# Two graph layers on eight cores: degrees due three units ahead of a phase's end, transposed x asked for earlier, diagonals two units ahead

## The chip, the cores and the metric

The kernel runs on the 8 cores of one Trainium2 chip. Every core does the same program on its own rolled copy of the inputs, and no core waits for another. The time of a run is that of the slowest core, in microseconds (us). TensorE is called PE here, VectorE DVE, ScalarE ACT, GpSimd POOL, and SyncE SP; SP issues every DMA of the kernel, in the order of its program.

## What is computed

Two graph layers over 4096 nodes with 256 features and a 4096 x 4096 matrix `adj`, each followed by a residual sum and a layer norm:

```python
deg = jnp.sum(adj, axis=1)
dinv = (deg + 1.0) ** (-0.5)
aug = dinv[:, None] * (adj + jnp.eye(n)) * dinv[None, :]
x = layernorm(x + relu(aug @ x @ weight))
...
x = layernorm(x + sigmoid(attn_a * x_a + attn_b * x_b))
```

In the second layer `x_a` is a masked softmax of additive scores times `x @ W_sa`, and `x_b` is `adj @ (x @ W_gcnb) + b_gcnb`. The change touches the first layer alone: the degrees, `dinv`, and the product `aug @ (x @ weight)`.

## The kernel before

The 4096 rows of a core's product are cut into 32 tiles of 128 nodes (the contraction side) and 8 chunks of 512 rows (the result side). The first layer goes through seven **phases**, in each of which a few tiles (4, 4, 4, 4, 4, 4 and 8 of them) are the stationary operand of PE. A tile can be used once its row of degrees is known, because it is scaled by `dinv`; that is why the work is staged so. The work of a phase is a list of **units**, numbered 0 to 135 over the whole kernel (phase 0 begins at unit 2, phase 1 at 18, phase 2 at 35, phase 3 at 52, phase 4 at 69, phase 5 at 86, phase 6 at 104). A unit of kind L is a block of two tiles by one chunk. Its numbers come in three passes, since fp32 is made of a high and a low part:

- `load_block` (L447 to L467): SP asks for the block, 512 KB, into one of six places of `raw`. It first waits until the unit that held the place has been split by DVE (`lo_ready`) and, where its columns are summed, summed by POOL (`sums_done`). Blocks of chunk 0 stay on the chip from the start and are not loaded.
- `high` (L1032): ACT writes `part_hi`. It waits for the block, and for PE to have used the unit six places back.
- `low` (L725): DVE writes `part_lo`, the rest of the block after `part_hi`.
- `unit` (L569): PE runs 12 matmuls, three (`part_hi` with `sta_hi`, `part_lo` with `sta_hi`, `part_hi` with `sta_lo`) for each tile and half. After the last unit of a chunk DVE adds the bank to `agg` (`keep`, L739).

Units of kind Y are the product `x @ weight` for the four tiles of the next phase. They read the transposed x, which SP asks for in `load_xt` (L445) into `nodes`; a place of `nodes` first holds a chunk-0 block that stays, so the load waits until that block has been split.

**Degrees.** For the tiles of the next phase the sum of a row of `adj` is put together from three sources: ACT sums pieces of rows that SP loads (`load_row` L436, `row_sum` L1017, four places, so a piece is asked for only when the piece four before it has been summed); POOL adds the columns of blocks that go by (`left_sum`, L1163) and PE turns these sums by small matmuls into a column (`left_degrees`, L603 and L606). DVE adds them up (`degrees`, L759 and L762), POOL takes the power -0.5 (`roots`, L1172), ACT scales and rounds the four tiles into `sta_hi` (`stationary_high`, L1041), and DVE writes the rest into `sta_lo` (`stationary_low`, L770). PE begins the next phase when all of that phase's `sta_lo` is there. POOL also adds 1 to the diagonal of a **diagonal unit** (`diagonal`, L1150), and ACT's `high` of such a unit waits for it. In phase 1 the diagonal units are the last two, 33 and 34; in phase 2 they are 48 and 49, which two more units follow.

**The order** is not found at run time: each engine walks through the same list of units and does a step where a number says so. `AHEADS[k]` says how many units before the end of phase k the degrees for phase k+1 are due: DVE does `degrees` after the unit that is so far from the end, POOL does `roots` one unit later in its own walk, PE does `left_degrees` two units before, and the pieces of rows are spread evenly over the units up to there (`phase_steps`). `STA_HIGH` and `STA_LOW` say for each value of `AHEADS` at which of the last units the two halves of `sta_hi` and the four quarters of `sta_lo` are written. `XT_AT` is the place in a phase where SP asks for the transposed x of the next one. In POOL's walk, a diagonal unit is served ahead of the `left_sum` of the unit before it.

```python
AHEADS = [3, 4, 5, 5, 5, 5]
STA_LOW = {3: (1, 1, 1, 1), 4: (2, 1, 1, 1), 5: (3, 2, 1, 1)}
...
if u.n == START[k + 1] - AHEADS[k]:
    degrees(k + 1)
```

## Time and profile before

| | us |
|---|---|
| median of 3 runs | 574.82 (573.85 to 590.57) |
| the profiled execution's own time | 574.63 |
| its span (core 7, the slowest) | 572.8 |
| spans of the eight cores | 562.4 to 572.8 |
| PE busy, core 7 | 520.2 (91% of the span) |
| DVE busy | 434.7 (76%) |
| ACT busy | 312.4 (55%) |
| POOL busy | 251.3 (44%) |

The profile is of one execution, on the slowest core. The execution took 1.8 us more than that core's span; that part lies before the first and behind the last instruction. A row of the timeline gives the start, the duration, the engine, the line, the operation, what it writes and reads, how often, and in brackets the idle time before it with what ended it. A busy share says little here: in the first 220 us the limits change from stage to stage, and what counts is which wait PE has, and what was late for it.

### The profile page before, as it was taken

The numbers are of one execution on the slowest core, as the hardware profiler recorded it, in microseconds if no ns is written. First come the engines' busy times: TensorE is split into PE (matmuls) and PEld (weight loads), VectorE is DVE, ScalarE is ACT, GpSimd is POOL, SyncE is SP. The second block draws the span as 40 slices with busy tenths as digits, with TensorE's granted clock in tenths as the row PEclk, the third lists the DMA queues.
The fourth block names the chain that finished last, engine by engine and source line by source line (L and its number), as shares of the span: only waits on it lengthen the run. The fifth ranks groups of instructions, "written<-read, shape, count | busy, mean of one in ns | idle before, by whom it ended". The sixth has DMA issues, their size and how long they took to land.

```text
span 572.8 us, 6778 instructions; the slowest of 8 cores (562.4 to 572.8 us)
## 1 busy us (share of the span) xinstructions
PE 520.2 (91%) x2378; PEld 432.2 (75%) x2378; DVE 434.7 (76%) x585; ACT 312.4 (55%) x425; POOL 251.3 (44%) x197
## 2 busy tenths in 40 slices
PE   2739898999699979999999999999899999989894
PEld 2737677788588858888888898888688877868683
DVE  2764458866877898689688858579989998898845
ACT  2107667475745655484374556346775395848511
POOL 0200667869969956489162200025330715408001
PEclk9757999999989989999999999999999999989898
DMA  8996999899389829795585926974254271310000
GB/s 206 351 311 191 301 318 321 287 263 360 124 251 340 277 70 338 229 359 188 166 302 165 364 100 252 338 257 157 75 220 153 96 258 73 148 73 2 1 1 37
DMA packets 31107, 119.15 MB, mean 208 GB/s; under 512 B 4064, under 2 KB 5088, under 8 KB 27488
## 3 DMA queue, kind: packets, MB, share of 16 engines
q1 hardware_dynamic: 31072, 118.71, 61.4%
q8 instruction: 19, 0.31, 0.2%
q14 instruction: 16, 0.13, 0.1%
HBM read 118.17 MB, written 0.52 MB: 207 GB/s over the span
## 4 chain that ended last, share of the span: by engine, by line
PE 42%; POOLq 18%; issue 18%; DVE 8%; POOL 7%; DMA 2%; ACT 2%; SPq 1%; DVEq 1%; ACTq 0%
PE bank_l L569 19%; PE bank_a L569 17%; POOLq L1167 10%; POOLq L1165 7%; POOL deg_left L1180 3%; DVE part_lo L725 3%; DMA raw<-in_blocks 2%; PE bank_e L646 2%; PE bank_e L569 2%; DVE agg L844 2%; DVE agg L739 1%; DVE sta_lo L770 1%; SPq L477 1%; POOL rstd L1194 1%; PE bank_t L663 1%
## 5 line engine op out<-in xcount | busy, mean ns | idle before, releaser
L725 DVE TENSOR_TENSOR part_lo<-raw,part_hi 128x1024 fp32r<-128x1024 f32 (+1 forms) x110 | 180.6, 1656 | 49.5 <-ACT part_hi L1032 48.9
L1032 ACT ACTIVATE part_hi<-raw 128x1024 fp32r<-128x1024 f32 (+1 forms) x110 | 135.5, 1243 | 102.0 <-POOL raw L1150 35.6
L1163 POOL TENSOR_TENSOR deg_left<-deg_left,raw 128x512 f32<-128x512 f32 x88 | 151.5, 1722 | 44.8 <-DMA raw<-in_blocks 34.4
L569 PE MATMUL bank_l<-part_hi,sta_hi 128*128 128x512 f32 x288 | 117.0, 407 | 13.6 <-DVE part_lo L725 11.1
L569 PE MATMUL bank_a<-part_hi,sta_hi 128*128 128x512 f32 x272 | 108.9, 401 | 8.3 <-DVE part_lo L725 8.2
L569 PE MATMUL bank_l<-part_lo,sta_hi 128*128 128x512 f32 x288 | 115.6, 402 | 0.0
L569 PE MATMUL bank_l<-part_hi,sta_lo 128*128 128x512 f32 x288 | 114.9, 400 | 0.0
L569 PE MATMUL bank_a<-part_lo,sta_hi 128*128 128x512 f32 x272 | 107.3, 394 | 0.0
L569 PE MATMUL bank_a<-part_hi,sta_lo 128*128 128x512 f32 x272 | 107.0, 394 | 0.0
L1180 POOL TENSOR_TENSOR deg_left<-deg_left,nodes 128x256 f32<-128x256 f32 x32 | 31.8, 1023 | 106.7 <-ACT deg_left L1059 106.7
L569 PEld LDWEIGHTS bank_l<-part_hi,sta_hi 128*128 128x128 f32 x288 | 56.0, 195 | 27.6 <-issue 11.7
L1017 ACT ACTIVATE pieces<-pieces 128x1024 f32<-128x1024 f32 (+1 forms) x64 | 62.0, 969 | 14.5 <-DMA pieces<-in_rows 14.5
L569 PEld LDWEIGHTS bank_a<-part_hi,sta_hi 128*128 128x128 f32 x272 | 51.8, 190 | 21.8 <-DVE part_lo L725 6.3
L569 PEld LDWEIGHTS bank_l<-part_hi,sta_lo 128*128 128x128 f32 x288 | 56.2, 195 | 12.3
L569 PEld LDWEIGHTS bank_l<-part_lo,sta_hi 128*128 128x128 f32 x288 | 56.3, 196 | 11.5
L569 PEld LDWEIGHTS bank_a<-part_hi,sta_lo 128*128 128x128 f32 x272 | 51.9, 191 | 11.2
L569 PEld LDWEIGHTS bank_a<-part_lo,sta_hi 128*128 128x128 f32 x272 | 51.9, 191 | 10.4
L739 DVE TENSOR_TENSOR agg<-bank_l,agg 128x512 f32<-128x512 f32 x52 | 34.0, 682 | 11.6 <-PE bank_l L569 11.1
L739 DVE TENSOR_TENSOR agg<-bank_a,agg 128x512 f32<-128x512 f32 x42 | 28.3, 686 | 15.6 <-PE bank_a L569 15.5
L1172 POOL TENSOR_TENSOR dinv<-degp,half 128x4 f32<-128x4 f32 (+1 forms) x7 | 10.5, 1500 | 66.5 <-DVE degp L762 47.4
L1150 POOL TENSOR_TENSOR raw<-raw,eye_sb 128x128 f32<-128x128 f32 x32 | 23.9, 768 | 32.9 <-DMA raw<-in_blocks 31.8
L569 PE MATMUL bank_e<-part_hi,sta_hi 128*128 128x512 f32 x80 | 32.6, 407 | 2.1 <-DVE part_lo L725 2.1
(145 smaller groups left out, 676.9 us busy)
## 6 DMA issues: line engine op xcount, KB each, us to landing
raw<-in_blocks SPq DMA_DIRECT2D x90, 512.0 KB, 8.8
pieces<-in_rows SPq DMA_DIRECT2D x52, 512.0 KB, 9.4
raw<-in_blocks SPq DMA_DIRECT2D x16, 1024.0 KB, 6.5
raw<-in_own SPq DMA_DIRECT2D x8, 1024.0 KB, 5.0
nodes<-in_xt SPq DMA_DIRECT2D x6, 512.0 KB, 6.6
nodes<-in_blocks SPq DMA_DIRECT2D x6, 512.0 KB, 15.5
pieces<-in_rows SPq DMA_DIRECT2D x12, 256.0 KB, 9.3
stay<-in_blocks SPq DMA_DIRECT2D x4, 512.0 KB, 18.6
```

The source lines that it names most:

```text
L569: ins = pe.matmul(banks[h][:], sta[:, s, h * P:(h + 1) * P], mov[:, cols], start=first and n == 0, stop=last and n == len(order) - 1)
L646: ins = pe.matmul(banks_of(u)[j // 2][:, (j % 2) * D:(j % 2 + 1) * D], sta[:, at], mov[:, h, :], start=h == 0 and m == 0, stop=h == H - 1 ...
L725: dve.tensor_tensor(part(part_lo, u), source(u), part(part_hi, u).bitcast(F32), ALU.subtract).then_inc(lo_ready, 1)
L739: dve.tensor_tensor(agg[:, u.i, h, :], banks[h][:], agg[:, u.i, h, :], ALU.add).then_inc(kept[h], 1)
L844: dve.tensor_tensor(start_sum, source(first) if s.done == 2 else start_sum, source(s), ALU.add).then_inc(dve_summed, 1 + (s.done == 2))
L1017: act.activation(piece, piece, ACT.Copy, accum_out=deg_parts[:, st, w:w + 1]).then_inc(row_done, 1)
L1032: act.activation(part(part_hi, u), source(u), ACT.Copy).then_inc(hi_ready, 1)
L1150: ins = pool.tensor_tensor(square, square, eye_sb[:], ALU.add)
L1163: ins = pool.tensor_tensor(to, p, q, ALU.add)
L1165: pool.drain()
L1167: pool.drain()
L1180: pool.tensor_tensor(val[:, r, :], val[:, r, :], nodes[:, RT * c + r, :], ALU.add).then_inc(added, 1)
```

## The change

Degrees for the next phase are due three units ahead of the end in phases 0, 1 and 2 (3, 4 and 5 units before); with that value all of `sta_hi` and all of `sta_lo` are written behind the last unit of the phase. The transposed x is asked for at a place of its own in each phase, and the load waits only for those blocks that lie in its own place of `nodes`. POOL serves a diagonal unit two units ahead in its walk, not one.

```diff
-XT_AT = 6
+XT_AT = {0: 0, 1: 6, 2: 2, 3: 2, 4: 2, 5: 6}
...
-AHEADS = [3, 4, 5, 5, 5, 5]
-STA_HIGH = {3: (1, 1), 4: (2, 1), 5: (3, 2)}
-STA_LOW = {3: (1, 1, 1, 1), 4: (2, 1, 1, 1), 5: (3, 2, 1, 1)}
+AHEADS = [3, 3, 3, 5, 5, 5]
+STA_HIGH = {3: (1, 1), 5: (3, 2)}
+STA_LOW = {3: (1, 1, 1, 1), 5: (3, 2, 1, 1)}
...
                         if k > 0:
-                            sp.wait_ge(lo_ready, max(u.n for u in UNITS if u.kind == "L" and u.stays and u.k <= min(k, 3)) + 1)
+                            sp.wait_ge(lo_ready, max(u.n for u in UNITS if u.kind == "L" and u.stays and u.tiles[0] < min(16, z // 2)) + 1)
...
-                    if what == "unit" and step.n == START[k] + XT_AT:
+                    if what == "unit" and k < LAST and step.n == START[k] + XT_AT[k]:
                         load_xt(k)
...
-                    for soon in UNITS[u.n + 1:u.n + 2]:
+                    for soon in UNITS[u.n + 2:u.n + 3]:
                         if soon.diagonal and 0 < soon.n - START[0] - 1 and soon.k < LAST:
                             diagonal(soon)
                             pool.drain()
```

Three places show how the instructions move. On DVE, at the end of phase 1, before (the first row is the split of unit 31, `degp` is the degrees, `sta_lo` the stationary operand of phase 2, and the last row is the sum of chunk 3 out of its bank):

```order
L725 TENSOR_TENSOR part_lo<-raw,part_hi 128x1024
L759 TENSOR_REDUCE degp<-deg_parts 128x4
L762 TENSOR_TENSOR degp<-degp,bank_t 128x4
L725 TENSOR_TENSOR part_lo<-raw,part_hi 128x1024
L739 TENSOR_TENSOR agg<-bank_a,agg 128x512 x2
L725 TENSOR_TENSOR part_lo<-raw,part_hi 128x1024
L770 SCALAR_TENSOR_TENSOR sta_lo<-nodes,dinv,sta_hi 128x256
L725 TENSOR_TENSOR part_lo<-raw,part_hi 128x1024
L770 SCALAR_TENSOR_TENSOR sta_lo<-nodes,dinv,sta_hi 128x256 x3
L739 TENSOR_TENSOR agg<-bank_l,agg 128x512 x2
```

and in the changed kernel (the first row is units 31 and 32, the last is units 35 and 36 of phase 2):

```order
L725 TENSOR_TENSOR part_lo<-raw,part_hi 128x1024 x2
L739 TENSOR_TENSOR agg<-bank_a,agg 128x512 x2
L759 TENSOR_REDUCE degp<-deg_parts 128x4
L762 TENSOR_TENSOR degp<-degp,bank_t 128x4
L725 TENSOR_TENSOR part_lo<-raw,part_hi 128x1024 x2
L770 SCALAR_TENSOR_TENSOR sta_lo<-nodes,dinv,sta_hi 128x256 x4
L739 TENSOR_TENSOR agg<-bank_l,agg 128x512 x2
L725 TENSOR_TENSOR part_lo<-nodes,part_hi 128x1024 x2
```

The degrees stand one unit later, and the four `sta_lo` stand together behind the split of unit 34.

On POOL, at the same place, before (the first row ends with the sum of unit 31; then the diagonal of 33, the power for phase 2, the sum of 32, and the diagonal of 34):

```order
L1163 TENSOR_TENSOR deg_left<-deg_left,raw 128x512 x20
L1150 TENSOR_TENSOR raw<-raw,eye_sb 128x128 x2
L1172 TENSOR_TENSOR dinv<-degp,half 128x4
L1163 TENSOR_TENSOR deg_left<-deg_left,raw 128x512 x2
L1150 TENSOR_TENSOR raw<-raw,eye_sb 128x128 x2
```

and in the changed kernel (the first row ends with the sum of unit 30):

```order
L1163 TENSOR_TENSOR deg_left<-deg_left,raw 128x512 x18
L1150 TENSOR_TENSOR raw<-raw,eye_sb 128x128 x2
L1163 TENSOR_TENSOR deg_left<-deg_left,raw 128x512 x2
L1150 TENSOR_TENSOR raw<-raw,eye_sb 128x128 x2
L1163 TENSOR_TENSOR deg_left<-deg_left,raw 128x512 x2
L1172 TENSOR_TENSOR dinv<-degp,half 128x4
```

Each diagonal has moved ahead of one more sum, and the power behind one more sum.

On SP, from the end of phase 1 into phase 2, before (the first row is the loads of units 30 to 34; then two pieces of rows for phase 3, the load of unit 37, and so on):

```order
L467 DMA raw<-in_blocks 128x1024 [waits sums_done,lo_ready] x5
L436 DMA pieces<-in_rows 128x1024 [waits row_done] x2
L467 DMA raw<-in_blocks 128x1024 [waits sums_done,lo_ready]
L436 DMA pieces<-in_rows 128x512 [waits row_done]
...
L436 DMA pieces<-in_rows 128x512 [waits row_done]
L445 DMA nodes<-in_xt 128x1024 [waits lo_ready]
L467 DMA raw<-in_blocks 128x1024 [waits lo_ready]
```

and in the changed kernel (the first row is units 31 to 34):

```order
L467 DMA raw<-in_blocks 128x1024 [waits sums_done,lo_ready] x4
L436 DMA pieces<-in_rows 128x1024 [waits row_done] x2
L445 DMA nodes<-in_xt 128x1024 [waits lo_ready]
L467 DMA raw<-in_blocks 128x1024 [waits sums_done,lo_ready]
L436 DMA pieces<-in_rows 128x512 [waits row_done]
```

The load of transposed x has moved from ahead of unit 41's block to ahead of unit 37's. Ahead of this stretch, in phase 1, one piece of rows fewer stands before each block from unit 25 on; unit 28's block now comes ahead of the piece that came ahead of it.

## Rows read from the trace of the kernel before

**Rows 1.** Span and granted TensorE clock of two cores

```profile
core 2: 570.5 us, clock 0.954
...
core 7: 572.8 us, clock 0.951
```

**Rows 2.** Timeline of PE, core 7: first matmuls of units 18, 34, 35, 37, 51, 52

```profile
100.91 0.47 PE L569 MATMUL bank_l<-part_hi,sta_hi 128*128 128x512 f32 x1 [1.96 <-DVE part_lo L725]
...
149.31 0.50 PE L569 MATMUL bank_a<-part_hi,sta_hi 128*128 128x512 f32 x1 [0.77 <-DVE part_lo L725]
...
155.99 0.77 PE L569 MATMUL bank_l<-part_hi,sta_hi 128*128 128x512 f32 x1 [3.67 <-DVE part_lo L725]
...
164.39 0.39 PE L569 MATMUL bank_a<-part_hi,sta_hi 128*128 128x512 f32 x1
...
204.57 0.50 PE L569 MATMUL bank_a<-part_hi,sta_hi 128*128 128x512 f32 x1 [0.69 <-DVE part_lo L725]
...
209.84 0.73 PE L569 MATMUL bank_l<-part_hi,sta_hi 128*128 128x512 f32 x1 [2.25 <-DVE part_lo L725]
```

**Rows 3.** Chain that ended last: units 52 and 53, then 56 and 57

```profile
209.84 7.33 PE bank_l L569 x24
...
222.61 5.44 PE bank_l L569 x24
```

**Rows 4.** Windows (us, busy and count of PE, PEld, DVE, ACT, POOL, clock, DMA share, GB/s)

```profile
155.99:164.56 8.57, 8.57 (x25) 6.80 (x26) 7.36 (x6) 3.73 (x8) 5.29 (x3) 0.64 0.54 161
```

**Rows 5.** Timeline of DVE, core 7, end of phase 1

```profile
137.53 0.16 DVE L762 TENSOR_TENSOR degp<-degp,bank_t 128x4 f32<-128x4 f32 x1 [0.88 <-PE bank_t L606]
...
142.18 2.35 DVE L725 TENSOR_TENSOR part_lo<-raw,part_hi 128x1024 fp32r<-128x1024 f32 x1 [1.07 <-ACT part_hi L1032]
144.45 1.51 DVE L770 SCALAR_TENSOR_TENSOR sta_lo<-nodes,dinv,sta_hi 128x256 fp32r<-128x256 f32 x1
147.89 1.36 DVE L725 TENSOR_TENSOR part_lo<-raw,part_hi 128x1024 fp32r<-128x1024 f32 x1 [1.93 <-ACT part_hi L1032]
149.18 4.38 DVE L770 SCALAR_TENSOR_TENSOR sta_lo<-nodes,dinv,sta_hi 128x256 fp32r<-128x256 f32 x3
153.48 1.27 DVE L739 TENSOR_TENSOR agg<-bank_l,agg 128x512 f32<-128x512 f32 x2
154.68 3.43 DVE L725 TENSOR_TENSOR part_lo<-nodes,part_hi 128x1024 fp32r<-128x1024 f32 x2
```

**Rows 6.** Operations on sta_lo over the whole kernel (ns, min/median/max)

```profile
L770 DVE SCALAR_TENSOR_TENSOR sta_lo<-nodes,dinv,sta_hi x32: 471/717/1532, 43.8 to 353.4; 128x256 fp32r<-128x256 f32 x32
```

**Rows 7.** Timeline of POOL, core 7: sums of units 28 and 31, then the tail of phase 1

```profile
124.23 3.53 POOL L1163 TENSOR_TENSOR deg_left<-deg_left,raw 128x512 f32<-128x512 f32 x2 [3.00 <-DMA raw<-in_blocks]
...
135.55 4.42 POOL L1163 TENSOR_TENSOR deg_left<-deg_left,raw 128x512 f32<-128x512 f32 x2 [0.16 <-issue]
140.12 0.88 POOL L1150 TENSOR_TENSOR raw<-raw,eye_sb 128x128 f32<-128x128 f32 x2 [0.16 <-issue]
141.16 1.02 POOL L1172 TENSOR_TENSOR dinv<-degp,half 128x4 f32<-128x4 f32 x1 [0.16 <-issue]
142.15 3.52 POOL L1163 TENSOR_TENSOR deg_left<-deg_left,raw 128x512 f32<-128x512 f32 x2
```

**Rows 8.** Waits of the whole kernel (us in total, times, longest)

```profile
ACT part_hi L1032 <- POOL raw L1150: 35.6, 7, 9.6
```

**Rows 9.** Waits in SP's queue (us in total, times, longest)

```profile
SPq L445 <- DVE part_lo L725: 22.1, 3, 13.5
```

**Rows 10.** Timeline of SP, core 7: a piece of rows in phase 1, transposed x in phase 2

```profile
115.56 0.33 SPq L436 DMA_DIRECT2D pieces<-in_rows  x1
...
158.14 0.33 SPq L445 DMA_DIRECT2D nodes<-in_xt  x1
```

**Rows 11.** The page: DMA in 40 slices of 14.3 us, and the blocks' time to landing

```profile
GB/s 206 351 311 191 301 318 321 287 263 360 124 251 340 277 70 338 229 359 188 166 302 165 364 100 252 338 257 157 75 220 153 96 258 73 148 73 2 1 1 37
...
raw<-in_blocks SPq DMA_DIRECT2D x90, 512.0 KB, 8.8
```

## The prediction

> **What bounds the kernel now.** I read the list of cores first [rows 1]: core 7 ends last, at 572.8 us, core 2 next, at 570.5, so the time is that of core 7 until it has lost more than 2.3 us against the others. Then PE's timeline on core 7. From the first unit on PE has a matmul nearly all the time; what can be won is what PE waits for and what it then runs slowly. The reader is to see in [rows 2] that the large waits stand where a phase begins: 1.96 us before unit 18, 0.77 before unit 34 and 3.67 before unit 35, 0.69 before unit 51 and 2.25 before unit 52, each ended by DVE's `part_lo`. A second cost hides behind the wait. Units 35 and 36 begin at 155.99 and unit 37 at 164.39, so the two take 8.40 us, while two units take 5.44 at full clock [rows 2, 3]; the clock granted in that stretch is 0.64 [rows 4], between the levels of 1.2 and 2.4 GHz, after a wait in which PE did nothing for 3.67 us. Units 52 and 53 take 7.33 [rows 3].
>
> So the two phase ends that the change touches cost:
> - end of phase 1: 0.77 + 3.67 idle, and 8.40 - 5.44 = 2.96 of slow clock: 7.40 us;
> - end of phase 2: 0.69 + 2.25 idle, and 7.33 - 5.44 = 1.89 of slow clock: 4.83 us.
>
> Together 12.23 us is the most that the change can win there. The end of phase 0 has three units' distance already and keeps its 1.96.
>
> Next I read what was late. On DVE [rows 5] the split of unit 33 waits 1.07 us and that of unit 34 waits 1.93 for ACT's `part_hi`; between them stands one `sta_lo`, behind them three more, then the chunk's sum, and only then the split of unit 35, from 154.68. ACT in turn waited for POOL's diagonals (seven waits, 35.6 us in the whole kernel [rows 8]), and POOL was in a row of sums: that of unit 31 to 139.97, then the diagonal of 33, the power, the sum of 32 [rows 7]. So POOL's order decides over ACT, ACT over DVE, and DVE over PE.
>
> **The change part by part.** *Diagonals two ahead.* Unit 33's diagonal goes ahead of the sum of 31, and unit 34's ahead of the sum of 32. That is the same work in another order: two diagonals of 0.88 us; a sum costs up to 4.42 [rows 7]. ACT's waits for units 33 and 34 shrink by a sum each, so their splits are done before DVE needs its time for `sta_lo`. The 0.77 before unit 34 goes.
>
> *Degrees three ahead.* In phase 1 they go one unit later, in phase 2 two. DVE's degrees of phase 2 follow PE's small matmuls, which move one unit back, 5.44 / 2 = 2.72 us: from 137.53 + 0.16 = 137.69 to 140.41 [rows 3, 5]. From there DVE has in a row, by distances between starts in [rows 5]: the splits of 33 and 34, 2.27 (142.18 to 144.45) and 1.29 (147.89 to 149.18); four `sta_lo` at (153.48 - 149.18) / 3 = 1.43, so 5.73; the chunk's sum, 1.20; and the split of 35, which I take as 1.22, half a microsecond under the mean of the two in the row of 3.43, since the first of a pair is the quicker of them. The sum is 11.7, so unit 35 is split at 152.1. PE could begin it at 149.31 - 0.77 + 2.72 = 151.3 [rows 2]. A wait of 0.8 us stays of 4.44, and it is too short for the slow clock behind it: 0.69 and 0.77 are followed by single matmuls of 0.50, 3.67 by 0.77 [rows 2]. The nearest place that already has the new order is the end of phase 0, with 1.96. Bounds are 0 and 3.67; I take 1.4, between 0.8 and 1.96. At the end of phase 2 the distance is the same, four units of PE from the degrees to the next phase, and so is the list on DVE; I take 1.4 again, with bounds of 0 and 2.25.
>
> What hides all this is that the power comes in time. DVE wants the first `sta_lo` at 140.41 + 3.56 = 144.0. POOL's power now stands behind the sum of 32 and the diagonal of 34: at the old pace it would begin at 141.16 + 3.52 + 0.88 and two steps of 0.16, at 145.9, not at 141.16 [rows 7]. So POOL has to be about 4 us earlier than before. I think that it nearly is, for the reason that follows.
>
> *Rows spread wider and transposed x.* In phase 1 one piece of rows fewer stands ahead of each block from unit 25 on. At 115.56 SP got past a piece that had waited for ACT [rows 10]; unit 28's block was asked for right behind it, and POOL stood 3.00 us for that block [rows 7]. Now the block stands ahead of that piece, so this wait goes. The load of transposed x in phase 1 waits for one split fewer, at least one split of 1.2 us sooner. Together some 4 us of POOL's time, which is what the power needs. In phase 2 SP stood for transposed x up to 13.5 us (three such waits, 22.1 in all [rows 9]) until 158.14 [rows 10], with unit 41's block behind it in the queue. Now the load stands four units earlier and asks only for a split that is long done. PE did not wait there, so I cost this at nothing by itself; but PE will be 6 us earlier in phase 2, and without it this queue would be what PE runs into. Cover gone, it costs those 6 us.
>
> *Other diagonals.* In phases 3 to 5 POOL may stand for a diagonal unit's block ahead of a sum. The degrees there are due five units ahead, so a sum that slips by one block's landing has room behind it; I cost it at 0, with 0 to 1 us as its bounds.
>
> A limit that speaks against earlier loads is how fast they come. The page shows slices of 360 and 364 GB/s at most, and 263 in the slice from 114.6 to 128.9 us, in which unit 28's block and the next ones travel [rows 11]: there is room. The Trainium skill (HBM Reference, Specifications) says that two cores of one memory domain get about 358 GB/s each when both stream, which the trace's best slices agree with. By it a block of 512 KB takes an estimated 1.46 us, and the eight transfers from the piece at 115.56 to unit 33's block would take 11.7 us; the sum stays as it is.
>
> The sum: 12.23 - 2 x 1.4 = 9.4 us, from the profiled execution's own 574.63: 565.2. The execution lies 0.2 under the median of the runs shown.
>
> **The rivals.** *POOL is not earlier.* Blocks may come no sooner, since pieces still wait for ACT. For it: POOL's other sums before that place follow one another with 0.16 between [rows 7]. Then the power ends at 145.9 + 1.0, `sta_hi` for two tiles at 147.8, and 5.73 + 1.20 + 1.22 later unit 35 is split, at 156.0, where it was before. The first end gains nothing, the second 4.83 - 1.4 = 3.4: 571.2.
>
> *All waits go.* `sta_lo` takes 0.47 us at its shortest and 1.5 next to POOL's sums [rows 5, 6]. Where POOL has run dry, four of them cost 3.8 less and both residues are gone: 574.63 - 12.23 = 562.4. Against it: POOL will have phase 2's blocks at hand, as it had at 142.15. The Trainium skill (SBUF — State Buffer, two separate sides) says that DVE with two SBUF inputs and POOL take a shared pair of ports as an exclusive lock; by that rule 1.43 is the price as long as POOL sums, and the spread of the durations agrees.
>
> *A diagonal's block is late (slower).* POOL works in order, so if unit 33's block has not landed when the sum of 30 ends, the sums of 31 and 32 and the power stand behind it. From the first rival on, each microsecond of this wait is one on PE; above 3.4 us of it the kernel is slower than before. A block takes 8.8 us in the median from its issue to landing [rows 11]; with one such time as the wait it is 574.63 - 3.4 + 8.8 = 580.0. Against it: a unit's place is asked for four or more units ahead.
>
> *Another core takes over.* If core 2 wins less than 7.1 us, it ends last; with 5 it would be 570.5 - 5 + 1.8 = 567.3.
>
> **How the numbers follow.** My forecast has 0.55, POOL not earlier 0.15, all waits gone 0.20, the late block 0.05, core 2 0.05. What a measurement of this kernel can tell from no change is about 2%, that is 563.1 and below, or 586.1 and above. Below 563.1 lie the case without waits and some 0.13 of the forecast's own spread (562.4 to 568): 0.33. Above 586.1 I leave 0.02. The range that leaves out two in ten goes from 561.5, a little under the case without waits, to 572.5, a little over POOL not earlier. The likeliest result is a gain of 1.6%, within what counts as the same.
>
> **What would show it.** Right: before unit 35 PE waits 0.5 to 2 us, unit 34 none, units 35 and 36 take about 5.5 us, and PE begins unit 35 near 152 and unit 52 near 200 to 201 on a core that began unit 18 near 101; SP's waits at transposed x fall from 22.1 to under 5; POOL's 3.00 for unit 28 is gone; ACT's waits for POOL's diagonals fall well under 35.6. Wrong: the wait before unit 35 is still near 3.7, or POOL stands for unit 33's or 48's block and its power comes after 145; or PE gains at both ends and gives it back in phases 3 to 6.

## The result and the profile after

The changed kernel takes 569.6 us (median of five runs, 568.91 to 570.57) against 573.85 for the kernel before in the same comparison. The ratio is 0.9935, with a 95% interval of 0.9916 to 0.9955: a gain of 0.65%, real, but far under 2%. One run of the kernel before, 590.57 us, fell into a slower state of the chip and is not in the ratio. The forecast was a gain of 1.6%, 565.2 us. The profiled execution took 568.91 us. The spans of its two slowest cores, to set beside [rows 1]:

```profile
core 6: 567.1 us, clock 0.962
core 7: 564.9 us, clock 0.960
```

Another core ends last now. The eight cores begin unit 18 between 94.4 and 100.5 us (95.8 to 100.9 before), and in each of these two profiles the last to begin it, core 7 then and core 6 now, also ends last. So core 6 after stands beside core 7 before. Its PE, at the places of [rows 2] (the first matmuls of units 18, 35, 37 and 52):

```profile
100.46 0.65 PE L569 MATMUL bank_l<-part_hi,sta_hi 128*128 128x512 f32 x1 [1.96 <-DVE part_lo L725]
...
155.37 0.77 PE L569 MATMUL bank_l<-part_hi,sta_hi 128*128 128x512 f32 x1 [2.83 <-DVE part_lo L725]
...
162.45 0.39 PE L569 MATMUL bank_a<-part_hi,sta_hi 128*128 128x512 f32 x1
...
204.48 0.47 PE L569 MATMUL bank_l<-part_hi,sta_hi 128*128 128x512 f32 x1
```

The two ends went apart. Before unit 52 nothing is left, not even a bracket: 0.00 to 0.07 us on all eight cores, and none before units 34 and 51. Before unit 35 PE still waits 2.83 us here, and 3.24 in the mean of the cores, where it was 3.67 [rows 2]. The slow clock behind that wait has stayed too. The granted clock over units 35 and 36 is 0.79 (0.64 in [rows 4]); columns as there:

```profile
155.37:163.00 7.63, 7.63 (x27) 6.16 (x28) 7.63 (x5) 5.96 (x10) 5.22 (x4) 0.79 0.97 304
```

The chain that ended last shows what the wait is made of. Followed back from unit 35, it runs over DVE's split, the chunk's sum, four `sta_lo`, ACT's `sta_hi` and the power of POOL, and from there not to the degrees, but over the sum of unit 32 (POOLq is POOL's sequencer at that sum's lines) to the diagonal of unit 34:

```profile
139.74 1.24 POOL raw L1150
...
141.53 1.32 POOLq L1165
...
142.97 2.12 POOLq L1167
...
145.24 1.81 POOL dinv L1172
...
147.49 0.50 ACT sta_hi L1041
...
148.02 4.91 DVE sta_lo L770 x4
152.93 1.20 DVE agg L739 x2
154.13 1.14 DVE part_lo L725
...
155.37 7.25 PE bank_l L569 x24
...
204.55 5.66 PE bank_l L569 x24
```

The last row answers to [rows 3]: units 52 and 53 take 5.66 us, not 7.33, so the slow clock has gone with the wait there. DVE at the end of phase 1 (against [rows 5]): the degrees, the two splits of units 33 and 34, then a wait of 1.85 for ACT's `sta_hi`, the four `sta_lo`, and the split of 35:

```profile
142.02 0.16 DVE L762 TENSOR_TENSOR degp<-degp,bank_t 128x4 f32<-128x4 f32 x1
142.10 4.07 DVE L725 TENSOR_TENSOR part_lo<-raw,part_hi 128x1024 fp32r<-128x1024 f32 x2
148.02 4.91 DVE L770 SCALAR_TENSOR_TENSOR sta_lo<-nodes,dinv,sta_hi 128x256 fp32r<-128x256 f32 x4 [1.85 <-ACT sta_hi L1041]
...
154.05 3.43 DVE L725 TENSOR_TENSOR part_lo<-nodes,part_hi 128x1024 fp32r<-128x1024 f32 x2
```

And POOL (against [rows 7]): the sums of units 28 and 30, the diagonal of 33, the sum of 31, the diagonal of 34, the sum of 32, the power.

```profile
121.07 4.41 POOL L1163 TENSOR_TENSOR deg_left<-deg_left,raw 128x512 f32<-128x512 f32 x2 [0.16 <-issue]
...
130.20 2.73 POOL L1163 TENSOR_TENSOR deg_left<-deg_left,raw 128x512 f32<-128x512 f32 x2 [0.16 <-issue]
134.78 1.12 POOL L1150 TENSOR_TENSOR raw<-raw,eye_sb 128x128 f32<-128x128 f32 x2 [1.84 <-DMA raw<-in_blocks]
136.05 3.53 POOL L1163 TENSOR_TENSOR deg_left<-deg_left,raw 128x512 f32<-128x512 f32 x2 [0.16 <-issue]
139.74 1.66 POOL L1150 TENSOR_TENSOR raw<-raw,eye_sb 128x128 f32<-128x128 f32 x2 [0.16 <-issue]
141.56 3.53 POOL L1163 TENSOR_TENSOR deg_left<-deg_left,raw 128x512 f32<-128x512 f32 x2 [0.16 <-issue]
145.24 1.80 POOL L1172 TENSOR_TENSOR dinv<-degp,half 128x4 f32<-128x4 f32 x1 [0.16 <-issue]
```

The wait of 3.00 us for unit 28's block is gone, and a new one of 1.84 for unit 33's block has come. The degrees are done at 142.18; the power begins at 145.24, as soon as the sum of 32 is out of the way, and ends 4.86 us after the degrees. Over the eight cores that distance is 4.86 to 5.84.

The new wait is not what makes the power late. It is 1.84 to 2.84 us on cores 2, 3 and 6; on the five others POOL stands at most 0.45 for that block, and the power ends 4.87 to 4.88 after the degrees all the same. Core 7 is one of the five, and its PE ran fast at unit 18 in both profiles (5.5 and 5.6 us for units 18 and 19), so it can be set beside [rows 7]: the diagonals of 33 and 34 and the power.

```profile
131.00 1.68 POOL L1150 TENSOR_TENSOR raw<-raw,eye_sb 128x128 f32<-128x128 f32 x2 [0.16 <-issue]
...
136.53 1.67 POOL L1150 TENSOR_TENSOR raw<-raw,eye_sb 128x128 f32<-128x128 f32 x2 [0.16 <-issue]
...
142.03 1.80 POOL L1172 TENSOR_TENSOR dinv<-degp,half 128x4 f32<-128x4 f32 x1 [0.16 <-issue]
```

On this core POOL's waits ahead of the sums of units 22 to 30 fell by 4.6 us in all. But counted from the start of unit 18 (98.51 here, 100.91 before), the sum of 30 ends only 2.1 us sooner, and the power begins 1.45 sooner than the old pace, 145.9, would have had it. The rest went into POOL's own instructions. From the sum of 25 on they follow one another with 0.16 between; the sums of 27 to 30 take 15.9 us and not 14.2, and the two diagonals 1.68 and 1.67 and not 0.88 each.

Two waits of the whole kernel, for [rows 8] and [rows 9]:

```profile
ACT part_hi L1032 <- POOL raw L1150: 35.9, 6, 9.5
```

```profile
SPq L445 <- DVE part_lo L725: 1.3, 1, 1.3
```

SP stands for transposed x 1.3 us, not 22.1. ACT's total for POOL's diagonals is where it was, 35.9. It hides that the waits at the end of phase 1 are gone (there is none between 23 and 269 us): one at 269.66, in phase 4, where PE waits for nothing, is 8.20 long. A total over the kernel says nothing about a place.

What of the profiled executions' 5.8 us of span (572.85 to 567.09, the spans of [rows 1] and of the first rows here, in hundredths)? The end of phase 1 gave 7.40 - (2.83 + 7.08 - 5.44) = 2.9 (units 35 and 36 from 155.37 to 162.45), the end of phase 2 gave 4.83 - (5.66 - 5.44) = 4.6, and 1.6 is lost at unit 18, where core 6 ran slowly (matmuls of 0.65 us) and core 7 had not (0.47 in [rows 2]). That makes 5.9, and it is in part luck that it comes so near: core 6 also began unit 18 0.45 us sooner, it took 1.1 us longer from unit 54 to the end, and some 0.5 lies between these places. In the mean of the cores PE takes 348.6 us from the start of unit 54 to its last matmul, 348.3 before: 0.3 us was given back later.

### The profile page after: what moved, and what is told of

Its sections match the earlier page's. It is cut to its first block, busy times and chain, and to the rows that moved or that the text cites. A ratio compares the mean times of both kernels' runs of the same rounds, so it can differ in the third digit from the quotient of the medians.

```text
span 567.1 us, 6778 instructions; the slowest of 8 cores (558.9 to 567.1 us)
## 1 busy us (share of the span) xinstructions
PE 514.9 (91%) x2378; PEld 428.4 (76%) x2378; DVE 436.2 (77%) x585; ACT 312.2 (55%) x425; POOL 257.8 (45%) x197
## 4 chain that ended last, share of the span: by engine, by line
PE 47%; issue 16%; POOLq 13%; DVE 8%; POOL 8%; DMA 4%; ACT 2%; SPq 1%; DVEq 1%; ACTq 0%
PE bank_l L569 21%; PE bank_a L569 19%; POOLq L1167 7%; DMA raw<-in_blocks 4%; POOLq L1165 4%; POOL deg_left L1180 4%; PE bank_e L646 3%; DVE part_lo L725 2%; PE bank_e L569 2%; DVE agg L844 2%; DVE agg L739 1%; DVE sta_lo L770 1%; POOL rstd L1194 1%; SPq L477 1%; POOL raw L1150 1%
## 5 line engine op out<-in xcount | busy, mean ns | idle before, releaser
L725 DVE TENSOR_TENSOR part_lo<-raw,part_hi 128x1024 fp32r<-128x1024 f32 (+1 forms) x110 | 185.5, 1705 | 48.7 <-ACT part_hi L1032 48.3
L1032 ACT ACTIVATE part_hi<-raw 128x1024 fp32r<-128x1024 f32 (+1 forms) x110 | 135.0, 1243 | 91.3 <-POOL raw L1150 35.9
L1163 POOL TENSOR_TENSOR deg_left<-deg_left,raw 128x512 f32<-128x512 f32 x88 | 148.9, 1692 | 41.4 <-DMA raw<-in_blocks 29.7
L569 PE MATMUL bank_l<-part_lo,sta_hi 128*128 128x512 f32 x288 | 114.3, 398 | 0.0
L569 PE MATMUL bank_a<-part_hi,sta_hi 128*128 128x512 f32 x272 | 107.1, 394 | 6.2 <-DVE part_lo L725 6.1
L569 PE MATMUL bank_a<-part_lo,sta_hi 128*128 128x512 f32 x272 | 105.9, 389 | 0.0
L1180 POOL TENSOR_TENSOR deg_left<-deg_left,nodes 128x256 f32<-128x256 f32 x32 | 34.1, 1095 | 105.0 <-ACT deg_left L1059 105.0
L1150 POOL TENSOR_TENSOR raw<-raw,eye_sb 128x128 f32<-128x128 f32 x32 | 29.1, 930 | 37.3 <-DMA raw<-in_blocks 36.3
L1172 POOL TENSOR_TENSOR dinv<-degp,half 128x4 f32<-128x4 f32 (+1 forms) x7 | 12.2, 1742 | 53.6 <-DVE degp L762 34.7
```

Of the source, the lines that this page charges most:

```text
L569: ins = pe.matmul(banks[h][:], sta[:, s, h * P:(h + 1) * P], mov[:, cols], start=first and n == 0, stop=last and n == len(order) - 1)
L725: dve.tensor_tensor(part(part_lo, u), source(u), part(part_hi, u).bitcast(F32), ALU.subtract).then_inc(lo_ready, 1)
L1032: act.activation(part(part_hi, u), source(u), ACT.Copy).then_inc(hi_ready, 1)
L1150: ins = pool.tensor_tensor(square, square, eye_sb[:], ALU.add)
L1163: ins = pool.tensor_tensor(to, p, q, ALU.add)
L1172: pool.tensor_tensor(dinv[:, a:b], degp1[:, a:b], half[:, 0:b - a], ALU.pow).then_inc(dinv_ready, 1)
```

## The experiments

**Theories.** A: the wait before unit 35 is set by POOL's order, the power behind the sum of unit 32. B: DVE's own list from the degrees on, lengthened by POOL's sums beside it. C: late blocks, for which POOL stands with sums behind. Eleven kernels were run, all but one in five rounds beside the kernel before. First all of them in one table; "wait" is PE's idle time before the unit, lowest to highest of the eight cores in the profiled run, and "power" how long after the degrees of phase 2 the power ends.

| kernel | us | ratio to before, 95% | wait 35 | power | wait 52 |
|---|---|---|---|---|---|
| before | | | 3.57 to 3.67 | 3.4 to 5.2 | 0.19 to 2.25 |
| after | 569.6 | 0.9935 (0.9916, 0.9955) | 2.83 to 3.67 | 4.9 to 5.8 | 0.00 to 0.07 |
| e1 leads alone | 570.99 | 0.9958 (0.9943, 0.9972) | 3.45 to 5.09 | 3.7 to 5.1 | 0.00 to 1.41 |
| e2 diagonals alone | 573.27 | 0.9997 (0.9981, 1.0013) | 1.58 to 3.66 | 3.8 to 6.7 | 2.20 to 2.24 |
| e3 transposed x alone | 571.43 | 0.9963 (0.9948, 0.9978) | 3.34 to 3.67 | 3.1 to 4.5 | 0.00 to 1.12 |
| e5 leads and x, no diagonals | 569.79 | 0.9935 (0.9916, 0.9955) | 1.20 to 5.09 | 2.0 to 6.6 | 0.00 to 1.34 |
| e4 after, power first | 566.87 | 0.9889 (0.9868, 0.9911) | 0.06 to 1.02, one core 3.89 | 2.0 to 4.2 | 0.12 to 2.03 |
| e8 power first, diagonals back | 570.07 | 0.9936 (0.9915, 0.9956) | 5.00 to 5.10 | 1.1 to 2.0 | 0.00 to 0.31 |
| e7 after, sum of 31 cut short | 565.07 | 0.9858 (0.9829, 0.9886) | 0.34 to 1.97 | 2.7 to 4.5 | 0.00 to 0.89 |
| e6 power first, phase 2 too | 567.04 | 0.9886 (0.9856, 0.9916) | 0.05 to 3.45 | 2.0 to 3.8 | 0.10 to 0.96 |
| e9 mixed order | 565.87 | 0.9871 (0.9849, 0.9894) | 0.00 to 1.45 | 2.0 to 3.8 | 1.45 to 2.11 |
| e10 mixed, phase 2 too | 563.68 | 0.9831 (0.9816, 0.9845) | 0.00 to 1.86 | 2.0 to 3.9 | 0.11 to 1.18 |
| e11 and phase 0 four ahead | 568.14 | 0.9903 (0.9887, 0.9920) | 0.00 | 2.0 | 0.12 to 1.27 |

**The parts of the change, each put alone into the kernel before.** e1:

```diff
-AHEADS = [3, 4, 5, 5, 5, 5]
+AHEADS = [3, 3, 3, 5, 5, 5]
```

> The kernel before with the lead of the degrees alone changed (3, 3, 3 units instead of 3, 4, 5). Theory A (the wait before unit 35 is set by POOL's power, which stands behind the sum of unit 32): the wait before unit 35 stays within 0.5 us of the 3.6 us of before or grows, since the degrees come one unit later and the blocks still come late; the wait before unit 34 falls below 0.3 us because the degrees no longer stand ahead of it; the waits before units 51 and 52 keep at least half of what they had, or go if the lead was their whole cause. Time 570 to 575 us. If the lead alone is the whole gain of the change (rival), the time is 569.6 us within 0.7 and unit 52 starts without a wait on every core.

As theory A has it: the wait before 34 is gone on all cores, the one before 35 has grown to 4.25 in the mean (3.65 before; on three cores it is 0.2 less than before). The end of phase 2 is freed in part. e2:

```diff
-                    for soon in UNITS[u.n + 1:u.n + 2]:
+                    for soon in UNITS[u.n + 2:u.n + 3]:
```

> The kernel before with the diagonal blocks' products two units ahead alone. POOL takes a diagonal earlier and the sum behind it later. Theory A: the last sum ahead of the power ends where it did within 1 us, the waits before units 35 and 52 stay (3.6 and 0.2 to 2.3 us over the cores), time 573 to 575 us. Rival: the diagonals' place is what frees the end of phase 2, and the wait before unit 52 goes; time 570 to 572 us.

The time is as expected and shows nothing, but the waits have moved: at the end of phase 1 they shrink on three cores to 1.6 to 2.4, at the end of phase 2 all cores have 2.2 us, and new ones come before units 50 and 51 (1.06 in the mean of the cores). With five units' lead the power of phase 3 now ends 4.4 to 7.8 us after the degrees there, 2.0 to 4.7 in the kernel before. e3:

```diff
-XT_AT = 6
+XT_AT = {0: 0, 1: 6, 2: 2, 3: 2, 4: 2, 5: 6}
...
-... u.stays and u.k <= min(k, 3)) + 1)
+... u.stays and u.tiles[0] < min(16, z // 2)) + 1)
...
-                    if what == "unit" and step.n == START[k] + XT_AT:
+                    if what == "unit" and k < LAST and step.n == START[k] + XT_AT[k]:
```

> The kernel before with the transposed x asked for where its place is free, alone. The stalls of the load queue in front of the transposed x go in phases 2 and 3, and units 28 and 33 have their blocks earlier. Theory A: POOL gains at most 1 to 2 us at unit 32, the wait before unit 35 stays above 2.5 us, time 572 to 575 us. Rival C (late blocks of units 28 and 33 set the wait before unit 35): that wait falls below 1.5 us here, time 569 to 571 us.

The wait before 35 stays above 3.3. The edit did not bring unit 28's block sooner everywhere: POOL still stands 2.1 to 4.2 us for it on cores 1, 2, 4 and 7. On cores 0, 3 and 6 it stands 0.6 at most for that block and the ones behind it, and the wait is 3.35 to 3.65 there too. So C falls as the main cause. The end of phase 2 goes from 1.50 us of waiting in the mean to 0.60, and the time is a little under the range. So this edit was not free in the prediction's sense: it earns 0.37% by itself. e5 is the change without the diagonals (`UNITS[u.n + 1:u.n + 2]` in it again):

> The changed kernel with the diagonals one unit ahead again, so that the leads and the transposed x stand alone. In phase 1 POOL then takes the diagonal of 33 behind the sum of 31, the sum of 32, the diagonal of 34 and only then the power. Theory A (the power stands behind a sum): the wait before unit 35 is longer than in the changed kernel by the diagonal of 34, 4 to 5.5 us, as with the lead alone; the end of phase 2 keeps at most 0.5 us of wait; time 569.5 to 571 us, at or a little over the changed kernel's 569.6. If the diagonals are what frees the end of phase 2, the wait before unit 52 comes back (1 to 2.4 us) and the time is 572 us or more.

The whole measured gain is there without the diagonals, 0.9935 both times. What they take from the wait before unit 35 (4.26 in the mean without them, 3.24 with) is seen in the trace, not in the time.

**The power ahead of the sum of 32.** e4 is the changed kernel with one line more:

```diff
-                    if u.n == START[k + 1] - AHEADS[k] + 1:
+                    if u.n == START[k + 1] - AHEADS[k] + (k != 1):
                         roots(k + 1)
```

> The changed kernel with one thing more: in phase 1 POOL takes the power of the degrees ahead of the sum of unit 32 and not behind it. Theory A (the power stands behind that sum, 2.9 us of the 5 between degrees and power): the power ends 2 to 3 us after the degrees instead of 5 to 6, the wait before unit 35 falls from 2.8 to 3.7 us to 0.3 to 1.5 us, and the slow clock behind it (1.6 to 2.6 us lost) goes on most cores; time 566 to 568 us. Rival B (VectorE's own list of two splits, four low parts, a copy and the split of unit 35 sets the wait): the wait stays at 2.5 us or more; time 569 to 570 us. If the power first makes the sum of unit 32 and with it the next degrees or diagonals late, the loss shows at units 36 to 38.

On seven cores the power ends 2.0 to 2.3 us after the degrees, the wait is 0.06 to 1.02, and no slow clock follows. POOL, core 7: the diagonal of 34, the power, which now waits for the degrees, and the sums of 32 and 37; then the diagonal of 49, the sum of 47 and the power at the end of phase 2:

```profile
138.48 1.66 POOL L1150 TENSOR_TENSOR raw<-raw,eye_sb 128x128 f32<-128x128 f32 x2 [0.16 <-issue]
141.00 1.93 POOL L1172 TENSOR_TENSOR dinv<-degp,half 128x4 f32<-128x4 f32 x1 [0.86 <-DVE degp L762]
142.91 2.87 POOL L1163 TENSOR_TENSOR deg_left<-deg_left,raw 128x512 f32<-128x512 f32 x2
145.94 2.74 POOL L1163 TENSOR_TENSOR deg_left<-deg_left,raw 128x512 f32<-128x512 f32 x2 [0.16 <-issue]
...
184.22 1.75 POOL L1150 TENSOR_TENSOR raw<-raw,eye_sb 128x128 f32<-128x128 f32 x2 [0.16 <-issue]
186.13 3.53 POOL L1163 TENSOR_TENSOR deg_left<-deg_left,raw 128x512 f32<-128x512 f32 x2 [0.16 <-issue]
190.09 1.93 POOL L1172 TENSOR_TENSOR dinv<-degp,half 128x4 f32<-128x4 f32 x1 [0.43 <-DVE degp L762]
```

DVE of the same core: the degrees, the splits of 33 and 34, the four `sta_lo`, the split of 35, and in phase 2 the split of 49:

```profile
140.76 0.16 DVE L762 TENSOR_TENSOR degp<-degp,bank_t 128x4 f32<-128x4 f32 x1
140.84 2.35 DVE L725 TENSOR_TENSOR part_lo<-raw,part_hi 128x1024 fp32r<-128x1024 f32 x2
143.91 5.05 DVE L770 SCALAR_TENSOR_TENSOR sta_lo<-nodes,dinv,sta_hi 128x256 fp32r<-128x256 f32 x4 [0.72 <-ACT sta_hi L1041]
...
150.08 3.44 DVE L725 TENSOR_TENSOR part_lo<-nodes,part_hi 128x1024 fp32r<-128x1024 f32 x2
...
187.14 1.36 DVE L725 TENSOR_TENSOR part_lo<-raw,part_hi 128x1024 fp32r<-128x1024 f32 x1 [1.92 <-ACT part_hi L1032]
```

A is shown, and B alone is refuted: DVE's list has the same order, its wait for `sta_hi` is 0.72, not 1.85, and PE's wait is gone. B has a share in it: the splits of 33 and 34 take 2.35 us and not 4.07, since POOL sums nothing beside them. At 4.07 the first `sta_lo`, which comes 3.0 after the degrees, would by these rows come about 1.0 later (an estimate). Part of the gain comes back as a loss 50 us later: before unit 52 most cores now wait 1.47 us and core 7 2.03. PE is some 4 us sooner (in the mean 2.4 of waiting and 1.7 of slow clock at the end of phase 1 are gone), and POOL is not: the diagonal of 49 stands behind the sum of 46, DVE's split of 49 waits 1.92 for it through ACT, and the degrees come behind that split. Core 1 missed the expectation: its POOL reached the diagonal of 33 at 133.68, after 2.29 us of standing for the block, with the sum of 31 behind it, and there the wait stayed (3.89). A late block alone does not do it: cores 0, 2, 3 and 4 stood 2.2 to 3.2 us for it and lost nothing. Their PE had run slowly at unit 18 and was 1.7 us late itself; core 1's had not. So by these rows C is a second cause, where the block is late and PE is not.

**Is it POOL's time or its order?** e7 leaves the changed kernel's order alone and sums 64 of unit 31's 512 columns; it leaves out the rest of that block's part of the column sums. That sum then takes 1.6 us and not 3.5, ahead of the power:

```diff
+                if u.n == 31:
+                    to, tile = to[:, 0:64], [b[:, 0:64] for b in tile]
```

> The changed kernel, with the sum of unit 31 over 64 columns in place of 512: it leaves out most of that block's part of the column sums, so the output differs. POOL comes some 2.5 to 3 us earlier at the sum of 32 and the power behind it; the order of all instructions is that of the changed kernel. Theory A as the prediction put it (were POOL some 4 us earlier at the power, a wait of 0.8 to 1.4 us would stay): the power ends 2 to 3.5 us after the degrees instead of 4.8 to 5.9, the wait before unit 35 falls from 3.0 to 3.8 us to 0.4 to 1.5 us, time 566.5 to 568 us. If it is the place of the power and not POOL's time (VectorE slowed down by sums next to it), the wait stays at 2.5 us or more; time 569 to 570 us.

The wait falls to 0.34 to 1.97 and the time to 565.07, under the range. On the cores that ran fast at unit 18 the power ends 43.2 us after the start of that unit, and 45.4 in the changed kernel: 2.2 sooner. The degrees end 1.0 sooner as well on these cores (39.6 and 40.6), so e7 does not part POOL's time from what its sums cost DVE ahead of the degrees. With POOL so much earlier the changed kernel takes about the time forecast for it, 565.2. That it is so near is luck: in the mean of the cores 1.21 us of waiting stay before unit 35 and 0.41 before unit 52, where the forecast had 1.4 twice.

**Are the diagonals needed?** e8 keeps the power first and puts the diagonals of 33 and 34 back to one unit ahead (`UNITS[u.n + 2 - (k == 1):u.n + 3 - (k == 1)]`):

> The changed kernel with the power ahead of the sum of 32 and the diagonals of 33 and 34 one unit ahead again, which is POOL's order of before at the end of phase 1. It asks about core 1 of the run with the power first, where POOL stood 2.3 us for unit 33's block with the sum of 31 behind it and a wait of 3.9 us stayed before unit 35. If late blocks in front of sums are the second cause there (theory C), no core stands for that block with a sum behind it; but the diagonal of 34 then stands behind the sum of 32 on every core, and its split with it, so the wait before unit 35 is 1 to 2.5 us on all cores and the time 567.5 to 569 us. If the diagonals' place decides nothing in phase 1, the time is 566.9 us within 0.7.

I had thought that it would cost 1 to 2.5 us; it costs 5.0 to 5.1 on every core, and the whole gain of e4. POOL, core 7: the power, the sum of 32, and the diagonal of 34 behind it:

```profile
140.53 1.02 POOL L1172 TENSOR_TENSOR dinv<-degp,half 128x4 f32<-128x4 f32 x1 [0.94 <-DVE degp L762]
141.52 3.04 POOL L1163 TENSOR_TENSOR deg_left<-deg_left,raw 128x512 f32<-128x512 f32 x2
144.72 0.88 POOL L1150 TENSOR_TENSOR raw<-raw,eye_sb 128x128 f32<-128x128 f32 x2 [0.16 <-issue]
```

DVE: the split of 34 waits 4.80 us for that diagonal through ACT, and all four `sta_lo` stand behind it, though the power was done at 141.55:

```profile
146.78 1.36 DVE L725 TENSOR_TENSOR part_lo<-raw,part_hi 128x1024 fp32r<-128x1024 f32 x1 [4.80 <-ACT part_hi L1032]
148.07 5.82 DVE L770 SCALAR_TENSOR_TENSOR sta_lo<-nodes,dinv,sta_hi 128x256 fp32r<-128x256 f32 x4
```

So two things must be early, the power and the split of 34, and unit 35 is split 8.1 us behind the later of them: 8.1 behind the end of the split of 34 in e1 and e8 on every core, 8.2 behind the power in the changed kernel, 1.0 of it ACT's `sta_hi`. The change took the split of 34 off the path and put the power on it.

**Orders that serve both.** e6 does at the end of phase 2 what e4 does at the end of phase 1:

```diff
-                    for soon in UNITS[u.n + 2:u.n + 3]:
+                    for soon in UNITS[u.n + 2 + (k == 2):u.n + 3 + (k == 2)]:
...
-                    if u.n == START[k + 1] - AHEADS[k] + 1:
+                    if u.n == START[k + 1] - AHEADS[k] + {1: 0, 2: -2}.get(k, 1):
```

> The changed kernel with the power ahead of the sum of unit 32, as in the run before, and in phase 2 the two diagonals (48, 49) one unit earlier still and the power ahead of the sum of 47. With the power first in phase 1 alone the wait before unit 52 was 1.6 us on most cores, with VectorE's degrees ending late, at 186.7 on core 0, because the split of unit 49 waits for its diagonal behind the sum of 46. If that is the cause, the wait before unit 52 falls under 0.5 us and the time is 565 to 566 us. If the wait is VectorE's own list from the degrees on, it stays at 1.3 us or more and the time is 566.5 to 567.5 us.

The wait before 52 does fall, to 0.48 in the mean from 1.37 in e4. The time doesn't: four cores have 2.5 to 3.5 us before unit 35 in this run. There POOL ends the sum of 31 between 0.4 us before and 0.8 after the degrees, and the diagonal of 34 still comes behind it. That is e4's core 1 again: on all four PE had run fast at unit 18, and two of them, 6 and 7, stood 1.5 and 2.0 us for unit 33's block; 1 and 3 did not stand for it. e9 therefore takes, at the end of phase 1, the sum of 31 first, then both diagonals, the power, the sum of 32 (with e4's line):

```diff
-                    for soon in UNITS[u.n + 2:u.n + 3]:
+                    for soon in (UNITS[START[2] - 2:START[2]] if u.n == START[2] - 3 else [] if u.n in (START[2] - 4, START[2] - 2) else UNITS[u.n + 2:u.n + 3]):
```

> The changed kernel with POOL's order at the end of phase 1 as sum of 31, diagonals of 33 and 34, power, sum of 32. So neither the power nor a diagonal stands behind the sum of 32, and the sum of 31 does not stand behind unit 33's block. If the runs so far are read rightly (the wait before unit 35 is the later of the split of unit 34 and the power, and 8.1 us of VectorE behind it), every core, those whose block of unit 33 is late too, has the power 2 to 3 us after the degrees and a wait of 0.2 to 1.3 us before unit 35, and the time is 564.5 to 566.5 us, under the 566.9 with the power first alone. If unit 34's block is then what POOL stands for, the late cores keep 2 us or more and the time is 566.5 to 568 us.

No core waits over 1.45 before unit 35, no slow clock follows there, and the time is as expected; on one core the power came 3.8 us after the degrees, not 2 to 3. e10 adds e6's edits of phase 2:

> The same order at the end of phase 1, and in phase 2 the diagonals of 48 and 49 one unit earlier and the power ahead of the sum of 47, which brought the wait before unit 52 from 1.7 to 0.6 us in the mean of the cores. Expected: waits of 0.2 to 1.3 us before unit 35 and 0.3 to 1.1 before unit 52, time 563.5 to 566 us, 0.5 to 1 us under the run with phase 1 alone. If the later sum of 47 makes blocks of phase 3 late, waits appear between units 53 and 62.

563.68 us, the fastest here, 1.0% under the changed kernel (0.9831 / 0.9935 = 0.9895). No waits came up between units 53 and 62. Two things were outside what was expected: core 4 waits 1.86 us before unit 35, and the time is 2.2 us under e9's, not 0.5 to 1. POOL of its slowest core, 0 (the sum of 31, the two diagonals, the power), and PE's first matmuls of units 35, without a wait, and 52:

```profile
130.87 4.33 POOL L1163 TENSOR_TENSOR deg_left<-deg_left,raw 128x512 f32<-128x512 f32 x2 [0.16 <-issue]
135.36 2.73 POOL L1150 TENSOR_TENSOR raw<-raw,eye_sb 128x128 f32<-128x128 f32 x2 [0.16 <-issue]
138.25 0.87 POOL L1150 TENSOR_TENSOR raw<-raw,eye_sb 128x128 f32<-128x128 f32 x2 [0.16 <-issue]
139.96 1.93 POOL L1172 TENSOR_TENSOR dinv<-degp,half 128x4 f32<-128x4 f32 x1 [0.84 <-DVE degp L762]
```

```profile
150.57 0.39 PE L569 MATMUL bank_l<-part_hi,sta_hi 128*128 128x512 f32 x1
...
199.28 0.47 PE L569 MATMUL bank_l<-part_hi,sta_hi 128*128 128x512 f32 x1 [1.18 <-issue]
```

e11 tries the remaining end, that of phase 0, on top of e10: `AHEADS = [4, 3, 3, 5, 5, 5]`, with the two lists for a lead of 4 put back.

> The same again with the degrees of phase 1 due 4 units ahead of the end of phase 0 (3 in the kernel before and in the changed one), the power one unit earlier with them. The wait before unit 18 is 2.1 us with 0 to 1.7 of slow clock behind it on every core and in every run so far, and no order on POOL explains it: the power ends 2.0 us after the degrees there. If it is VectorE's list from the degrees on, one unit more of lead takes the wait to 0 to 0.8 us and the time is 561 to 564.5 us. If pieces of rows for the degrees are not summed in time in phase 0, where blocks come late, PE or VectorE stands for them before unit 15 and the time is 564 to 568 us.

A miss: the wait before unit 18 is longer, 2.02 to 3.70 us (1.75 to 2.40 in e10), with a slow clock behind it on every core, and the kernel is slower than e10 by 4.5 us. DVE, core 2, has its degrees at 84.12 and then no gap: the splits of 15 and 16 and one `sta_lo`, then the split of 17, three `sta_lo`, and from 97.37 the split of 18.

```profile
90.64 2.33 DVE L725 TENSOR_TENSOR part_lo<-raw,part_hi 128x1024 fp32r<-128x1024 f32 x1
92.90 3.35 DVE L770 SCALAR_TENSOR_TENSOR sta_lo<-nodes,dinv,sta_hi 128x256 fp32r<-128x256 f32 x3
...
97.37 3.84 DVE L725 TENSOR_TENSOR part_lo<-nodes,part_hi 128x1024 fp32r<-128x1024 f32 x2
```

More lead did not free DVE; it is busy there without a break. That its list is the bound fits these rows, but I did not shorten it, so why the end of phase 0 costs what it does stays open.

## Why the prediction was wrong, point by point

- **The step that failed** is the last one on the power: "So POOL has to be about 4 us earlier than before. I think that it nearly is". The forecast took the waits for blocks that would go, 3.00 us and about 1 more, for time won at the power. On core 7 4.6 us of such waits did go, and the power began 43.52 us after the start of unit 18, where the old pace makes 145.9 - 100.91 = 44.97: 1.45 sooner, not 4. The rest went into longer sums and diagonals of POOL, which had no gap left; why they take longer was not tested apart. On core 6 the power began at 145.24, and there 1.84 went to unit 33's block as well. So the forecast had named the condition and the number, and was wrong to think it met. e7 makes POOL earlier, and the wait falls to 1.21 in the mean; e4 removes the need.
- Both signs of being wrong that the prediction names came: the wait before unit 35 is 2.83 to 3.67, and POOL stood for unit 33's block on core 6, with its power after 145. The order of events was that of the first rival, "POOL is not earlier", which had 0.15 and 571.2; it is the one in the chain above. The rival's reason was another, blocks that come no sooner, where unit 28's did come sooner. And it let the first end gain nothing, where 2.9 us were gained on the slowest core.
- **DVE's list**: 5.73 + 1.20 + 1.22 = 8.15 behind the splits was right in e1 and e8, where 8.1 is DVE's work alone. In e4 the same 8.1 is luck, since 0.72 of it is the wait for `sta_hi` and four `sta_lo` take 5.05, not 5.73. From the degrees to the split of 35 it was 11.7 in the forecast and 10.4 in e4 on the cores with the power in time, 2.0 to the power's end and 8.4 behind it. The two splits take 2.35 there, not 3.56, as POOL stands for the degrees meanwhile and sums nothing beside them. The degrees themselves ended 40.4 to 40.9 us after the start of unit 18 on the cores that ran fast there, where the forecast had 140.41 - 100.91 = 39.5: on core 7 DVE came to them without a gap, where it had waited 0.88 for PE before [rows 5].
- **The residue** of 1.4 before unit 35: with the power ahead of the sum PE waits 0.06 to 1.02 on seven cores of e4, so it was too high for that order; in e7, which has the order of the forecast, it is 1.21 in the mean. Before unit 52 it is 1.47 on most cores of e4 and 0.41 in the mean of e7. In the changed kernel itself it is 0, since PE comes to unit 52 later than forecast and finds everything there.
- **Diagonals two ahead**: the wait before unit 34 is gone, as was said, but they are not needed for that: in e1, without them, it is gone on all cores (in e5 two cores keep 0.9). What they won for the splits, the power behind one more sum undid. **Transposed x** "at nothing by itself" was wrong by 0.37%. **Other diagonals** at 0: right, no wait of PE in phases 3 to 5 has grown.
- **Sizing on one core.** 12.23 us was the loss of the slowest core. In the mean of the eight cores the two ends cost 0.65 + 3.65 + 2.03 of slow clock, and 0.11 + 1.50 + 0.51: 8.4. The end of phase 2 alone was 4.83 on core 7 and 2.1 in the mean. The slowest core is another one from execution to execution, so what can be won lies nearer to the mean. From unit 18 to unit 52 the cores take 106.8 us in the mean before, 103.7 after, 99.3 in e10: 3.1 and 7.5 us, against medians that fell by 4.25 and 9.6.
- The page that the prediction cited for DVE next to POOL, the Trainium skill's SBUF — State Buffer (SBUF: two separate sides), says that of a DVE instruction with two SBUF inputs and one of POOL that reads SBUF the one that starts first holds a shared pair of ports for the whole instruction, and the other waits. The trace of e4 agrees: four `sta_lo` in 5.05 us beside two sums of two instructions each, one for one, where the shortest in the changed kernel takes 0.47 (the row below). That the splits ran faster where POOL stood idle fits it too.

The operations on `sta_lo` in the changed kernel, as in [rows 6]:

```profile
L770 DVE SCALAR_TENSOR_TENSOR sta_lo<-nodes,dinv,sta_hi x32: 473/484/1537, 43.0 to 346.4; 128x256 fp32r<-128x256 f32 x32
```

## What to carry to other kernels

When a change moves a producer within an in-order engine, list everything that the consumer needs from that engine, and place all of it ahead of work that is needed later: here a power of 1 to 2 us stood behind a sum of 3.5 whose result goes into the degrees of the phase after. If a forecast rests on "this engine has to be so many microseconds earlier", look for the rows that would make it so, and if there are none, forecast the other case. Waits that go are no such rows: add up the engine's own instructions from its last gap on, since they set how early it can be. A wait that is removed makes the engine early at the next place, so look there for the next one, and size gains on the mean of the cores where the slowest changes from run to run.

## What the runs showed that was not expected

- The power, 4 elements a lane, takes 1.02 us where DVE runs no split as it begins (e8 on core 7, [rows 7]) and 1.80 to 2.08 where it runs one (the changed kernel on core 6, e4, e10).
- PE's slow clock does not follow the length of a wait alone. Behind the same 1.96 us before unit 18 PE ran matmuls of 0.65 us on core 6 of the changed kernel and of 0.47 on core 7 of the kernel before [rows 2]. The first cost 1.6 us. What decides between the two stays open; before unit 35, of 57 waits over 2.5 us in the thirteen profiles, 55 had the slow clock behind them and two, of 3.65 and 3.02 us, had not.
